# Convolution of two batches moved into the attention steps, with reordered steps and native silu, in a one-core conv, attention and routed-FFN kernel

## The chip, the cores and the metric

One NeuronCore of a Trainium2 chip runs the whole block. The metric is device microseconds of one execution, from the kernel's first to its last work on the core with what the launch adds around it; lower is better. All data are float32.

## What is computed

The reference takes x of shape (4, 128, 16, 16): 4 batches (images), 128 channels, 256 positions. In its essentials:

```python
xf = group_norm(x, 32 groups)                    # per batch and group of 4 channels
q, k, v = Wq xf + bq, Wk xf + bk, Wv xf + bv     # 250, 250, 128 channels
x = x + v @ sigmoid(q.T @ k)                     # the "convolution", per batch
t = tokens(x)                                    # 4 * 256 tokens of 128
t = t + attention(layer_norm(t))                 # 8 heads of 16, within a batch, softmax
z = layer_norm(t)
w = top-4-of-16 softmax shares of z @ gate_w + routing_bias
t = t + swiglu(z, sw1, sw2, sw3) + sum over e of w[e] * swiglu(z, w1[e], w2[e], w3[e])
```

with swiglu(z) = (silu(z @ w1) * (z @ w2)) @ w3 and 1365 hidden channels. The result goes back to (4, 128, 16, 16).

## The kernel before, in words

The work of each engine is written out by hand in program order, one block for each engine (SP line 234, GpSimd 319, ScalarE 450, VectorE 588, TensorE 887), and ordered across engines by semaphores alone. An engine that waits holds up everything behind it in its own order. `P` is 128; `B` is 4 batches of `N` = 256 positions; `NT` is 8 tiles of 128 tokens, two to a batch (`TPB`).

**Front.** SP loads x in one DMA (line 242), then Wq and Wk (243, 244) and the other weights; ACT's queue loads bias rows (452 to 455). Group norm takes a sum over x on VectorE (599), a matmul with a group matrix (890), the centred x (607), squares on ScalarE (462), a second matmul (906), the power -0.5 on GpSimd (350) and a scaling (620). TensorE transposes Wq and Wk (894, 896), brings the bias rows to partitions (901, 903) and transposes the other weights.

**Convolution.** For all four batches in turn: queries and keys (924, 926), copied out with their bias by ScalarE (468, 470); values and scores (`conv_scores`, 930); sigmoid on ScalarE (531); the outputs with x added (`conv_outputs`, 941); the tokens copied out with their layer-norm statistics on VectorE (`tokens`, 662; `norm_tokens`, 668). Each batch has its own two PSUM banks (`CA`, `CB`, 68 and 69).

**Attention.** For each batch, `norm_T`, `queries_keys` and `values` (951, 962, 968) make queries, keys and values; ScalarE scales the first two into `QZ` and `KM` (483, 485). Then come eight steps, one per tile i (loops at 1117 for TensorE, 803 VectorE, 536 ScalarE). A step takes `logits` (1030), `maxima` of them on VectorE (695), their transposes (`max_T`, 1042), `shifted` queries (704), the transposed logits (`logits_T`, 1051), `probs` as exp on ScalarE (493), `attend` (1062), `divide` (707), `project` (1081), and the residual with a layer norm (`residual`, 715; `norm`, 722). Step i computes logits and maxima of tile i + 1 and routes tile i - 1: `norm_tile_T`, `gate`, `route`, `prefixes`, `places`, `shares`; GpSimd then scatters the tile's rows by expert in four indirect DMAs (`scatter`, 373). Logits and transposed logits share four PSUM banks, `lg`.

**Fillers.** Steps 2 to 6 (`FFN_AT`, line 47) also do the shared swiglu of one earlier tile, tile i - 2, in six pieces: `filler_up` (995; five pieces with two 128-wide chunks of sb1 and sb2 each, the sixth with one of 85), `filler_tanh` on ScalarE (502), `filler_hidden` on VectorE as two passes (764, 765), since silu(a) is taken as a * (1 + tanh(a/2)) / 2, and `filler_downs` (1009), which runs in the step after. Two PSUM banks (`FG`) and two tanh buffers alternate, so piece f waits for VectorE to be done with piece f - 2:

```python
                if f >= 2:
                    pe.wait_ge(d_fh, f - 1)
```

**After the steps.** The shared swiglu of tiles 5 and 6 runs while the last scatters land (`shared_up`, `shared_downs`, from 1164); then comes a dynamic loop over the experts' slots of 128 rows (1184 to 1203), 41 of them here, with weights loaded by SP four experts ahead; then the shared tile 7 and the transposed output.

Of the kernel before, what the change touches and what calls it, by code (L numbers as in the profile page):

```python
# [12 lines left out]
P = 128  # L13
# [7 lines left out]
def hybrid_block_kernel(nc, x, Wq, bq, Wk, bk, Wv, bv, qkv_w, qkv_b, o_w, o_b,  # L21
# [25 lines left out]
    FFN_AT = {2: 0, 3: 1, 4: 2, 5: 3, 6: 4}  # L47
# [9 lines left out]
    with ExitStack() as ctx:  # L57
# [10 lines left out]
        CA = [bank[4], bank[2], bank[0], bank[6]]  # L68
        CB = [bank[5], bank[3], bank[1], bank[7]]

        FG, QB = bank[4:6], bank[5]
# [22 lines left out]
        table_out = sb("table_out", [P, 1])  # L94
# [15 lines left out]
        xc = sb("xc", [C, B, N])  # L110
        gn = xc
        stat = sb("stat", [C, 5, B])
        KTm = sb("KTm", [C, 2, HEADS, N])

        qc, kc = (KTm[0:OC, k, :, :].rearrange("p (b k) n -> p b k n", b=B) for k in range(2))
        QZ, KM = (KTm[:, 0, 4 * k:4 * k + 4, :].rearrange("p (b g) n -> p b g n", b=2) for k in range(2))
        QN = KTm[:, 1, 0:2, :].rearrange("p i (g q) -> p i g q", g=2)
        conv_out = sb("conv_out", [P, B * TPB * (C + N)])
        vT = conv_out[:, 0:B * TPB * C].rearrange("p (b t c) -> p b t c", b=B, t=TPB)
        alpha = conv_out[:, B * TPB * C:].rearrange("p (b t n) -> p b t n", b=B, t=TPB)  # L120
# [12 lines left out]
        PTs = sb("PTs", [P, 2, STRIPS, PARITIES * TPB, P])  # L133
        rs, valsT = sb("rs", [C, 2, P]), sb("valsT", [C, 2, P])
        th = sb("th", [P, 2, 2 * P])
        hs = conv_out[:, 0:2 * (FULL + 1) * P].rearrange("p (i k q) -> p i k q", i=2, k=FULL + 1)
# [38 lines left out]
        s_x, s_wqk, s_wts, s_brow, s_bias = sem("x_loaded"), sem("query_key_weights"), sem("front_weights"), sem("bias_rows"), sem("broadcast_biases")  # L175
# [13 lines left out]
        p_w, p_gm = sem("pe_weightsT"), sem("pe_group_stats")  # L189
# [9 lines left out]
        a_sq, a_qk, a_al = sem("act_squares"), sem("act_conv_qk"), sem("act_alpha")  # L199
        a_lnT, a_k, a_p, a_th = sem("act_lnT"), sem("act_qk"), sem("act_probs"), sem("act_tanh")  # L200
# [4 lines left out]
        d_w, d_sum, d_gn, d_v = sem("dve_weightsT"), sem("dve_sums"), sem("dve_gn"), sem("dve_conv_v")  # L205
        d_xc, d_var = sem("dve_centred"), sem("dve_variance")
# [7 lines left out]
        N_WTS, N_ROWS, N_BIAS = 4, 3, 4  # L214


        def step_items(i):

            batches = {}
            if i % 2 == 1 and i + 3 < NT:  # L220
                batches["lnT"] = (i + 3) // 2
# [1025 lines left out]
```

## Time and profile before

| what | value |
|---|---|
| time, median of 3 runs | 514.45 us (513.82 to 516.05) |
| the profiled execution, its own time | 516.56 us |
| its span, first to last instruction | 514.8 us |
| TensorE busy, share of the span | 473.7 us, 92% |
| VectorE, ScalarE, GpSimd busy | 201.4, 148.3, 139.8 us |
| mean granted clock of TensorE | 0.97 |

The profile is of one execution. PE is TensorE's matmul work, PEld its weight loads, DVE VectorE, ACT ScalarE, POOL GpSimd; a queue has a q at the end (SPq). L924 is line 924. A float32 matmul shows as two instructions. The profile's clock is a share of full speed, 1.00 for 2.4 GHz and 0.50 for 1.2; a busy TensorE is not one at its peak, as the ends of matmuls are modelled.

### The profile page before, as it was taken

To read this page: it belongs to the slowest core of one execution; us is meant where nothing else is said; L and a number is where in the kernel's file an instruction comes from. 1 tells how busy PE (TensorE), PEld (TensorE's weight loads), DVE (VectorE), ACT (ScalarE), POOL (GpSimd) and SP (SyncE) were. 2 spreads that over 40 slices of the span, in tenths; PEclk is the share of its full clock that TensorE was granted. 3 is DMA by queue.
4 is the path that set the end of the run, shared out by engine and by line. 5 is a ranking of instruction groups with operands and counts; after the bars stand their busy time and mean duration, and the time that the engine had idled before them with its cause. 6 is when DMAs were issued, how large, how long until landed. Compare 5 with 4: busy or idle time off the path is not lost.

```text
span 514.8 us, 12481 instructions
## 1 busy us (share of the span) xinstructions
PE 473.7 (92%) x4487; PEld 450.3 (87%) x4488; DVE 201.4 (39%) x562; ACT 148.3 (29%) x344; POOL 139.8 (27%) x331
## 2 busy tenths in 40 slices
PE   4996778998996999999999999999999999999997
PEld 4884566877885889999999999999999999999996
DVE  3244547766874322332332233233233323233322
ACT  2524323343323222232232223223223222213221
POOL 5216021331233502223132222123322222232230
PEclk9996769999999799999999999999999999999999
DMA  4999900000000101161611117966111658811103
GB/s 124 414 380 354 343 23 17 23 22 6 18 23 22 36 17 16 21 175 21 178 21 21 15 25 225 283 175 191 20 20 15 183 175 264 255 26 17 19 10 88
DMA packets 48198, 55.08 MB, mean 107 GB/s; under 512 B 4371, under 2 KB 42798, under 8 KB 47662
## 3 DMA queue, kind: packets, MB, share of 16 engines
q1 hardware_dynamic: 41224, 49.93, 29.9%
q0 software_dynamic: 6928, 4.82, 6.8%
q8 instruction: 16, 0.26, 0.2%
q14 instruction: 8, 0.07, 0.0%
q10 hardware_dynamic: 22, 0.00, 0.0%
HBM read 40.29 MB, written 14.45 MB: 106 GB/s over the span
## 4 chain that ended last, share of the span: by engine, by line
PE 67%; DMA 17%; DVE 8%; issue 4%; POOL 1%; ACT 1%; POOLq 0%; SPq 0%; DVEq 0%
PE bank L985 16%; DMA sums_by_token<-yout,row_u 14%; PE lg L978 10%; PE lg L979 10%; PE bank L978 4%; PE bank L979 4%; PE bank L1078 3%; PE bank L1017 2%; PE lg L1039 2%; PE lg L1059 2%; PE bank L1005 2%; PE bank L1006 2%; DMA xin<-rows_by_expert 1%; DMA wk_raw<-in_L_conv_Wk_dram 1%; PE bank L965 1%
## 5 line engine op out<-in xcount | busy, mean ns | idle before, releaser
L978 PE MATMUL lg<-xT,wb 128*128 128x128 f32 x656 | 127.2, 275 | 1.1 <-ACT xT L563 1.1
L979 PE MATMUL lg<-xT,wb 128*128 128x128 f32 x656 | 126.8, 275 | 0.0
L522 ACT ACTIVATE silu<-lg 128x512 f32<-128x512 f32 x88 | 52.6, 597 | 225.5 <-PE lg L979 225.5
L985 PE MATMUL bank<-wb,hid 128*128 128x128 f32 (+1 forms) x902 | 107.5, 275 | 0.0
L775 DVE TENSOR_TENSOR hid<-silu,lg 128x512 f32<-128x512 f32 x88 | 60.1, 687 | 118.6 <-ACT silu L522 114.1
L985 PEld LDWEIGHTS bank<-wb,hid 128*128 128x128 f32 (+1 forms) x902 | 103.9, 192 | 0.0
L978 PEld LDWEIGHTS lg<-xT,wb 128*128 128x128 f32 x656 | 99.5, 192 | 1.6 <-ACT xT L563 1.3
L979 PEld LDWEIGHTS lg<-xT,wb 128*128 128x128 f32 x656 | 99.5, 192 | 0.0
L436 POOL DMA_INDIRECT sums_by_token<-yout,row_u x41 | 64.2, 1565 | 86.8 <-DVE yout L876 78.7
L876 DVE TENSOR_SCALAR yout<-bank,w_cur 128x128 f32<-128x128 f32 x41 | 14.4, 351 | 106.0 <-PE bank L985 60.9
L979 PE MATMUL bank<-xT,wb 128*128 128x128 f32 (+1 forms) x246 | 47.4, 274 | 0.0
L978 PE MATMUL bank<-xT,wb 128*128 128x128 f32 (+1 forms) x246 | 47.4, 274 | 0.0
L378 POOL DMA_INDIRECT rows_by_expert<-zk,rows_u x32 | 31.4, 980 | 42.1 <-issue 42.1
L443 POOL COPY w_cur<-next_f 128x1 f32<-128x1 f32 x41 | 7.5, 183 | 121.1 <-DMA sums_by_token<-yout,row_u 121.1
L978 PEld LDWEIGHTS bank<-xT,wb 128*128 128x128 f32 (+1 forms) x246 | 35.7, 180 | 0.0
L979 PEld LDWEIGHTS bank<-xT,wb 128*128 128x128 f32 (+1 forms) x246 | 35.7, 179 | 0.0
L522 ACT ACTIVATE silu<-bank 128x256 f32<-128x256 f32 x88 | 29.0, 329 | 16.2 <-PE bank L979 14.0
L1005 PE MATMUL bank<-xa,sb 128*128 128x128 f32 (+1 forms) x110 | 23.5, 295 | 7.1 <-DVE conv_out L765 4.4
L350 POOL TENSOR_TENSOR rstd<-veps,minus_half 128x1 f32<-128x1 f32 (+1 forms) x12 | 7.4, 616 | 75.9 <-DVE veps L657 75.9
L775 DVE TENSOR_TENSOR hid<-silu,bank 128x256 f32<-128x256 f32 x88 | 27.0, 348 | 0.0
L695 DVE TENSOR_REDUCE mx<-lg 128x4 f32<-128x1024 f32 x16 | 18.9, 1222 | 19.1 <-PE lg L1039 19.1
L1005 PEld LDWEIGHTS bank<-xa,sb 128*128 128x128 f32 (+1 forms) x110 | 16.2, 187 | 10.4 <-DVE conv_out L765 6.7
(206 smaller groups left out, 548.5 us busy)
## 6 DMA issues: line engine op xcount, KB each, us to landing
wb<-in_L_ffn_w_dram SPq DMA_DIRECT2D x32, 682.5 KB
wb<-in_L_ffn_w_dram SPq DMA_DIRECT2D x16, 640.0 KB
rows_by_expert<-zk SPq DMA_DIRECT2D x4, 2080.0 KB, 13.4
xin<-rows_by_expert SPq DMA_DIRECT2D x42, 65.0 KB, 1.8
sb<-in_L_ffn_sw_dram SPq DMA_DIRECT2D x2, 682.5 KB
wb<-in_L_ffn_w_dram SPq DMA_DIRECT2D x16, 42.5 KB
sums_by_token<-yout,row_u POOLq DMA_INDIRECT x41, 3.3
sb<-in_L_ffn_sw_dram SPq DMA_DIRECT2D x1, 640.0 KB
```

The lines of the kernel that those rows point to most:

```text
L378: pool.indirect_dma_start(xs[:, :], bass.IndirectOffsetOnAxis(ap=rows_u[:, i, k:k + 1], axis=0), zk[:, i, k, :], None).then_inc(s_scat, 16)
L436: pool.indirect_dma_start(ys[:, :], bass.IndirectOffsetOnAxis(ap=row_u[:, 0:1], axis=0), yout[:], None, compute_op=ALU.add).then_inc(s_yst ...
L522: return act.activation(silu[0:rows, chunks[0]:chunks[-1] + 1, :].rearrange("p k t -> p (k t)"), GA[k][0:rows, :], ACT.Silu)
L695: ins = dve.tensor_reduce(mx[:, i % 2, g, HD * (1 - g)::SW], lg[:, :, g * N:(g + 1) * N], AX_X, ALU.max)
L775: return dve.tensor_mul(hid[0:rows, lo:hi, :].rearrange("p k t -> p (k t)"), silu[0:rows, lo:hi, :].rearrange("p k t -> p (k t)"), GB[k][0 ...
L876: dve.tensor_scalar(yout[:], YP[:, 0:C], w_cur[:, 0:1], None, ALU.mult).then_inc(d_y, 1)
L978: pe.matmul(GA[k][0:rows, at:at + P], u1[:, c0:c0 + rows], rhs, start=True, stop=True)
L979: ins = pe.matmul(GB[k][0:rows, at:at + P], u2[:, c0:c0 + rows], rhs, start=True, stop=True)
L985: ins = pe.matmul(YP[:, 0:C], hid[0:rows, c, :], dn[0:rows, c, :], start=(c == 0), stop=(c == FULL))
L1005: pe.matmul(FG[f % 2][0:rows, at:at + P], sb1[:, c0:c0 + rows], zT[:, j, :], start=True, stop=True)
L1006: ins = pe.matmul(FG[f % 2][0:rows, 2 * P + at:3 * P + at], sb2[:, c0:c0 + rows], zT[:, j, :], start=True, stop=True)
L1078: ins = pe.matmul(to[rows, :], of[:, g, t, rows], PTs[:, i % 2, s, g * TPB + t, :], start=(g == t == 0), stop=(g == t == 1))
```

## The change

- The convolution of batches 2 and 3 leaves the front. Its pieces (queries, keys, values, scores, outputs, tokens, token norms) stand in attention steps 0 to 3, between the attention's own operations. All four batches share banks 4 and 5 now (batch 1 has 2 and 3).
- The group norm takes mean and variance of a channel from bn_stats and bn_aggr, one matmul for both sums, and is done by pairs of batches. x comes in four DMAs; Wq and Wk are loaded from ACT's queue.
- The copies of Wq's transpose, of keys and the scaling of the first keys are divided anew between ScalarE and VectorE.
- sigmoid(s) becomes (1 + tanh(s/2)) with a factor 0.5 in the values.
- The eight steps are written out: 0 to 2 by hand, 3 to 7 in a loop. Routing is spread over more steps (`prefixes`, `places`, `shares` of tile i - 2 in step i).
- The fillers move from steps 2 to 6 to steps 3 to 7, and all but their first piece stand together at the end of a step. They use ScalarE's Silu, with a table load ahead of and behind the pieces of a step, each with a dummy activation of one element, and one multiply on VectorE.
- `PTs` and `hs` have one buffer instead of two; the buffers that shared memory with the convolution's are their own.

The diff, cut to its core ("..." marks what is left out):

```diff
-    FFN_AT = {2: 0, 3: 1, 4: 2, 5: 3, 6: 4}
+    FFN_AT = {3: 0, 4: 1, 5: 2, 6: 3, 7: 4}
+    FRONT = 2
...
-        CA = [bank[4], bank[2], bank[0], bank[6]]
-        CB = [bank[5], bank[3], bank[1], bank[7]]
+        QA, QB = bank[4], bank[5]
+        CA, CB = [QA, bank[2], QA, QA], [QB, bank[3], QB, QB]
+        VB = [bank[6][:, 128:384], QB[:, 0:256], QB[:, 0:256], QB[:, 0:256]]
...
-            sp.dma_start(xa[:], x_c).then_inc(s_x, 16)
-            sp.dma_start(wq_raw[:], Wq.rearrange("(k p) c -> p k c", k=2)).then_inc(s_wqk, 16)
-            sp.dma_start(wk_raw[:], Wk.rearrange("(k p) c -> p k c", k=2)).then_inc(s_wqk, 16)
+            for b in range(B):
+                sp.dma_start(xa[:, b, :], x_c[:, b, :]).then_inc(s_x[b], 16)
...
+            norm_tile(0)
+            norm_batch(2)
+            residual_bias([2], 3)
+            norm_tile(1)
+            pool.wait_ge(d_tag, 1)
+            scatter(0)
+            norm_tile(2)
+            scatter(1)
+            norm_batch(3)
+            norm_tile(3)
+            residual_bias([3], 4)
+            scatter(2)
+            for i in range(4, NT):
+                norm_tile(i)
+                scatter(i - 1)
...
+            act.dma_start(wq_raw[:], Wq.rearrange("(k p) c -> p k c", k=2)).then_inc(s_wqk, 16)
+            act.dma_start(wk_raw[:], Wk.rearrange("(k p) c -> p k c", k=2)).then_inc(s_wqk, 16)
             act.dma_start(b_rows[:, 0:O], bq.unsqueeze(0)).then_inc(s_brow, 16)
...
+            def conv_alpha(b):
+                act.wait_ge(p_s, b + 1)
+                if b >= 2:
+                    act.wait_ge(p_x1, b - 1)
+                to = alpha[:, b % 2, :, :].rearrange("p t n -> p (t n)")
+                act.activation(to, CA[b][:, :], ACT.Tanh, scale=0.5).then_inc(a_th, 1)
+                act.wait_ge(a_th, b + 1)
+                act.activation(to, to, ACT.Copy, bias=1.0).then_inc(a_al, 1)
...
             def probs(i):
                 act.wait_ge(p_lt, i + 1)
-                if i >= 2:
-                    act.wait_ge(p_o, i - 1)
+                if i:
+                    act.wait_ge(p_o, i)
...
+            for i in range(3, NT):
+                f = NS * FFN_AT[i]
+                probs(i)
+                if i == 3:
+                    conv_alpha(3)
+                if i == 4:
+                    norm_T(3)
+                shares(i - 2)
+                if i == 4:
+                    norm_tile_T(i - 1)
+                    queries_keys(3)
+                act.activation(table_out[:, 2 * i:2 * i + 1], group_mean[:, 0:1], ACT.Silu)
+                if i != 4:
+                    filler_silu(f)
+                    norm_tile_T(i - 1)
+                rows_copied(i - 1)
+                if i == 4:
+                    filler_silu(f)
+                for m in range(1, NS):
+                    filler_silu(f + m)
+                act.activation(table_out[:, 2 * i + 1:2 * i + 2], group_mean[:, 0:1], ACT.Exp)
...
+            def group_stats(h):
+                for b in (2 * h, 2 * h + 1):
+                    dve.wait_ge(s_x[b], 16)
+                    ins = dve.bn_stats(gst[:, b, :], xa[:, b, :])
+                link(ins)
+                for b in (2 * h, 2 * h + 1):
+                    ins = dve.bn_aggr(gmv[:, b, :], gst[:, b, :])
...
             def filler_hidden(f):
...
-                link(dve.scalar_tensor_tensor(out=to, in0=th[0:rows, f % 2, 0:w], scalar=1.0, in1=FG[f % 2][0:rows, 0:w], op0=ALU.add, op1=ALU.mult))
-                dve.scalar_tensor_tensor(out=to, in0=to, scalar=0.5, in1=FG[f % 2][0:rows, 2 * P:2 * P + w], op0=ALU.mult, op1=ALU.mult).then_inc(d_fh, 1)
+                dve.tensor_mul(hs[0:rows, SMALL[m][0]:SMALL[m][-1] + 1, :].rearrange("p k t -> p (k t)"), fsilu[0:rows, f % 2, 0:w],
+                               FG[f % 2][0:rows, 2 * P:2 * P + w]).then_inc(d_fh, 1)
...
+            for i in range(3, NT):
+                f = NS * FFN_AT[i]
+                if i == 3:
+                    residual(2)
+                    conv_values(3)
+                    norm(2)
+                else:
+                    filler_sum(FFN_AT[i - 1])
+                places(i - 2)
+                shares(i - 2)
+                if i + 1 < NT:
+                    maxima(i + 1)
+                if i != 4:
+                    filler_hidden(f)
+                if i + 1 < NT:
+                    shifted(i + 1)
+                if i == 3:
+                    tokens(3)
+                if i == 4:
+                    values(3)
+                    filler_hidden(f)
+                filler_hidden(f + 1)
+                divide(i)
+                filler_hidden(f + 2)
+                gate(i - 1)
+                filler_hidden(f + 3)
+                filler_hidden(f + 4)
+                residual(i)
+                filler_hidden(f + 5)
+                route(i - 1)
+                norm(i)
+                if i == 3:
+                    norm_tokens(3)
...
+            conv_in(0)
+            conv_in(1)
...
+            conv_values(0)
+            conv_scores(0)
+            conv_values(1)
+            conv_scores(1)
+            conv_outputs(0)
+            conv_outputs(1)
+            norm_T(0)
+            queries_keys(0)
+            logits(0)
+            values(0)
+            norm_T(1)
+            queries_keys(1)
+            max_T(0)
+            values(1)
+            logits_T(0)
+            pe.wait_ge(d_gn, 3)
+            conv_queries(2)
+            pe.wait_ge(d_V, 2)
+            conv_keys(2)
+            logits(1)
+            attend(0)
+            conv_values(2)
+            max_T(1)
+            conv_scores(2)
+            logits_T(1)
+            project(0)
+            conv_outputs(2)
+            logits(2)
+            attend(1)
+            norm_tile_T(0)
+            max_T(2)
+            gate(0)
+            logits_T(2)
+            project(1)
+            norm_T(2)
+            logits(3)
+            prefixes(0)
+            queries_keys(2)
+            norm_tile_T(1)
+            attend(2)
+            max_T(3)
+            gate(1)
+            values(2)
+            pe.wait_ge(d_gn, 4)
+            conv_queries(3)
+            pe.wait_ge(d_V, 3)
+            conv_keys(3)
+            for i in range(3, NT):
+                f = NS * FFN_AT[i]
+                logits_T(i)
+                if i == 3:
+                    project(2)
+                    conv_values(3)
+                    conv_scores(3)
+                else:
+                    filler_downs(FFN_AT[i - 1])
+                if i == 4:
+                    norm_T(3)
+                if i + 1 < NT:
+                    logits(i + 1)
+                prefixes(i - 2)
+                if i == 3:
+                    pe.wait_ge(s_swl, 64)
+                    pe.wait_ge(a_th, 4)
+                if i == 4:
+                    queries_keys(3)
+                else:
+                    filler_up(f)
+                norm_tile_T(i - 1)
+                attend(i)
+                if i == 3:
+                    conv_outputs(3)
+                if i == 4:
+                    values(3)
+                if i + 1 < NT:
+                    max_T(i + 1)
+                if i == 3:
+                    pe.wait_ge(d_t, 4)
+                if i == 4:
+                    filler_up(f)
+                    pe.wait_ge(d_V, 4)
+                filler_up(f + 1)
+                filler_up(f + 2)
+                gate(i - 1)
+                filler_up(f + 3)
+                filler_up(f + 4)
+                project(i)
+                filler_up(f + 5)
```

## Rows read from the trace of the kernel before

**Rows 1.** The page: the chain that ended last, shares of the span by engine.

```profile
PE 67%; DMA 17%; DVE 8%; issue 4%; POOL 1%; ACT 1%; POOLq 0%; SPq 0%; DVEq 0%
```

**Rows 2.** Busy time by stretch: length, PE, PEld, DVE, ACT, POOL, clock, DMA share, GB/s.

```profile
0.00:13.45 13.45, 5.93 (x26) 5.18 (x27) 4.35 (x16) 3.21 (x11) 7.11 (x16) 1.00 0.48 138
13.45:41.64 28.19, 25.39 (x134) 22.21 (x135) 11.88 (x54) 12.26 (x26) 5.41 (x13) 1.00 1.00 388
41.64:47.47 5.83, 3.00 (x24) 2.01 (x24) 3.31 (x7) 0.89 (x2) 5.77 (x79) 0.63 1.08 362
47.47:72.58 25.11, 19.19 (x250) 14.39 (x250) 12.22 (x34) 7.89 (x12) 2.10 (x22) 0.70 0.73 243
72.58:90.21 17.63, 15.40 (x177) 12.59 (x176) 11.01 (x37) 6.67 (x14) 4.67 (x5) 0.87 0.06 17
90.21:124.17 33.96, 30.06 (x393) 26.13 (x392) 23.80 (x77) 12.34 (x27) 8.95 (x10) 1.00 0.06 17
124.17:154.30 30.13, 28.23 (x382) 24.77 (x382) 23.10 (x73) 10.02 (x22) 8.94 (x10) 1.00 0.06 20
154.30:166.42 12.12, 7.31 (x129) 6.40 (x129) 6.36 (x29) 3.54 (x8) 4.47 (x5) 0.98 0.08 23
166.42:188.01 21.59, 19.48 (x141) 18.96 (x142) 7.42 (x27) 6.11 (x13) 8.04 (x10) 0.85 0.09 29
188.01:514.80 326.79, 319.69 (x2845) 317.69 (x2845) 97.97 (x212) 85.43 (x211) 84.37 (x164) 1.00 0.38 97
```

**Rows 3.** The timeline of the front: start, length, engine, line; what ended idle time.

```profile
4.54 1.22 DVE L599 TENSOR_REDUCE stat<-xa 128x4 f32<-128x1024 f32 x1 [4.44 <-DMA xa<-in_x_dram]
...
7.46 0.65 PE L894 MATMUL lg<-ident,wq_raw 125*128 125x125 f32 x2 [0.99 <-DMA wk_raw<-in_L_conv_Wk_dram]
...
10.16 0.99 PE L903 MATMUL bank<-ones,b_rows 1*128 1x1 f32 x4
...
13.45 2.07 PE L924 MATMUL bank<-xc,wqT 128*125 128x256 f32 x4 [0.61 <-DVE xc L620]
...
19.86 1.03 PE L924 MATMUL lg<-xc,wqT 128*125 128x256 f32 x4
```

**Rows 4.** The chain of waits in order of time, in the front.

```profile
28.27 1.73 PE lg L937 x8
...
39.56 1.02 ACT KTm L483 x2
```

**Rows 5.** The same view, step 6 of the attention.

```profile
139.24 1.10 PE lg L1059 x32
140.60 2.46 PE bank L1017 x22
143.06 1.08 PE lg L1039 x16
145.44 1.89 PE bank L1078 x64
```

**Rows 6.** Groups by line and shape, 0 to 215 us: busy us, mean ns, idle.

```profile
L695 DVE TENSOR_REDUCE mx<-lg 128x4 f32<-128x1024 f32 x16 | 18.9, 1222 | 19.1 <-PE lg L1039 19.1
L493 ACT ACTIVATE PTs<-lg 128x2048 f32<-128x2048 f32 x8 | 15.0, 1877 | 15.2 <-PE lg L1059 15.2
...
L765 DVE SCALAR_TENSOR_TENSOR conv_out<-conv_out,bank 128x256 f32<-128x256 f32 x25 | 10.5, 421 | 0.9
...
L775 DVE TENSOR_TENSOR hid<-silu,bank 128x256 f32<-128x256 f32 x5 | 2.1, 419 | 0.0
```

**Rows 7.** The timeline of step 6: first matmuls of the fourth and fifth pieces.

```profile
149.94 0.49 PE L1005 MATMUL bank<-xa,sb 128*128 128x128 f32 x2 [0.18 <-DVE conv_out L765]
...
151.65 0.49 PE L1005 MATMUL bank<-xa,sb 128*128 128x128 f32 x2 [0.56 <-DVE conv_out L765]
```

**Rows 8.** The timeline of ScalarE around its first sigmoid.

```profile
25.10 1.28 ACT L531 ACT_TABLE_LOAD   x1
...
26.39 0.60 ACT L531 ACTIVATE conv_out<-bank 128x512 f32<-128x512 f32 x1
```

More of the change, by code:

```diff
@@ L214, in hybrid_block_kernel @@
         N_WTS, N_ROWS, N_BIAS = 4, 3, 4
[L217 to L221, printed above, removed]
-            if i % 2 == 0 and i + 2 < NT:
-                batches["qk"] = i // 2 + 1
-            return batches
+        NORMS = ["gn0", "gn1", "ln0", "ln1", "tile0", "ln2", "tile1", "tile2", "ln3"] + [f"tile{i}" for i in range(3, NT)]
+        norm_no = {name: n + 1 for n, name in enumerate(NORMS)}
         block = ctx.enter_context(nc.Block())
@@ L501, in filler_tanh @@
                 rows, w = CHUNKS[SMALL[m][0]][1], len(SMALL[m]) * P
[L502 removed]
+                act.activation(fsilu[0:rows, f % 2, 0:w], FG[f % 2][0:rows, 0:w], ACT.Silu).then_inc(a_fs, 1)
             def rows_copied(i):
@@ L527, in shared @@
                     silu_of(k).then_inc(a_ssilu, 1)
-            for b in range(B):
-                act.wait_ge(p_s, b + 1)
-                act.activation(alpha[:, b, :, :].rearrange("p t n -> p (t n)"), CA[b][:, :], ACT.Sigmoid).then_inc(a_al, 1)
+            act.wait_ge(d_w, 1)
+            conv_qk(0)
+            conv_qk(1)
+            conv_alpha(0)
+            conv_alpha(1)
             norm_T(0)
@@ L672, in norm_tokens, with keys @@
                 ins.then_inc(d_ln, 1)
+            def keys(b):
+                dve.wait_ge(d_sb, 1)
+                dve.wait_ge(p_qkT, b + 1)
+                for g in range(PARITIES):
+                    ins = dve.tensor_scalar(KM[:, b % 2, g, :], QB[:, 0:N], qk_scale[:, 2 + g:3 + g], qk_bias[:, 2 + g:3 + g], ALU.mult, ALU.add)
+                ins.then_inc(d_km, 1)
             def values(b):
@@ L800, in _ @@
+            tokens(1)
+            norm_tokens(0)
+            norm_tokens(1)
+            keys(0)
             maxima(0)
+            shifted(0)
             values(0)
-            shifted(0)
-            for i in range(NT):
-                at = step_items(i)
-                f = NS * FFN_AT[i] if i in FFN_AT else None
-                if i - 1 in FFN_AT:
+            values(1)
+            maxima(1)
+            shifted(1)
+            conv_values(2)
+            divide(0)
+            residual(0)
@@ new lines, in _ @@
+            tokens(2)
+            norm(0)
+            maxima(2)
+            shifted(2)
+            norm_tokens(2)
+            gate(0)
+            divide(1)
+            route(0)
+            dve.wait_ge(s_zero, 16 * CLEARS)
+            dve.wait_ge(g_const, 5)
+            link(dve.reduce_sum(rows_below[:], before[:], AX_X))
+            dve.scalar_tensor_tensor(out=zk[:, :, :, C], in0=rows_below[:].unsqueeze(2).broadcast_to([P, NT, TOPK]), scalar=-1.0,
+                                     in1=row_base2[:], op0=ALU.mult, op1=ALU.add).then_inc(d_tag, 1)
```

444 lines of the change are left out of this document (215 added, 229 removed).

## The prediction

> **What bounds the kernel now.** I read the chain of waits by engine first, then busy time by stretch, then single rows of the timeline. The chain lies on TensorE for 67% of the span, with 17% on DMAs and 8% on VectorE [rows 1]: what counts is when TensorE runs, how fast, and what it waits for. The stretches [rows 2] tell three parts apart. From 188.01 us to the end the experts run: 326.79 us, TensorE busy for 319.69, clock 1.00. The change edits nothing there, and nothing that sets its length. The attention steps and what leads to them, 41.64 to 166.42, have TensorE idle in every stretch, most in the last step (7.31 busy of 12.12), and the granted clock at 0.63 and 0.70 in the two stretches after 41.64. The front takes 13.45 us before the first convolution matmul and 28.19 for four batches of convolution.
>
> The clock has its two levels here: a mean of 0.70 is a mix of 2.4 and 1.2 GHz, and the low level came after TensorE had been busy in 3.00 of 5.83 us [rows 2]. The first convolution matmuls also took 2.07 us where later ones of the same form took 1.03 [rows 3], though the clock row reads 1.00 there; I go by the durations.
>
> **The sum, in nine terms.** Unless a row is named, small pieces are estimates from durations of the same view.
>
> *Start, -3.4 us.* TensorE's first transposes wait until 7.46 for Wk's load, the bias matmuls end at 11.15, and only then come a second statistics matmul, the power on GpSimd and the scaling, up to 13.45 [rows 3]. After it, bn_stats needs one statistics matmul, which runs ahead of the weights' arrival, and normalising is done before the bias matmuls end. The loads of Wq and Wk move from SP's queue, behind x, to the head of ACT's. If Wk still lands when it did, convolution starts at 11.15: a gain of 2.3. If it lands as early as all of x did, before 4.54 [rows 3], the gain is 5.2. I take 10.0, nearer the first, since the same bytes share the same DMA engines. On ACT's queue the bias rows now stand behind two more issues, and the x pieces push Wv and what follows on SP back by one issue: both are covered by the bias matmuls. ACT's Square passes and a table load for them go, but were beside other work.
>
> *Front, -8.2 us (28.19 to 20.0).* Two batches fewer: per batch 1.73 us of scores [rows 4], about 1.8 of queries and keys (two passes of 1.03, overlapped [rows 3]) and 0.45 of values, twice: -7.9. The token norms of batches 0 and 1 no longer wait behind the outputs of 2 and 3: -1.6. The first keys are scaled on VectorE beside ACT's queries, which takes ACT's 1.02 us [rows 4] off: -0.9. Back come five weight transposes and three copies that moved into this stretch: +2.2. sigmoid becomes tanh and an add of 1 on ACT, 0.6 us more; the other batch's scores cover it for batch 0 and outputs of batch 0 for batch 1. From the first logits to the first transposed logits I leave 5.83 at 6.0 (+0.2): values of batch 1 now wait there for ACT's queries and keys.
>
> *Steps 0 and 1, -5.5 us (25.11 to 19.6).* A tile's attention is 5.5 us of TensorE at full clock: 1.10, 1.08 and 1.89 [rows 5] and some 1.4 of transposes, projection, gate and prefixes. A batch's convolution is 5.2. Work: 2 x 5.5 + 5.2 = 16.2; 2.5 for a slow clock in the first 6 us, as the stretch has now; 0.9 of waits. The pieces stand where TensorE waited for probs (1.877 on ACT [rows 6]) and for the maxima (two of 1.222 on VectorE). If the clock stays low through steps 0 to 2, it is 9 us worse.
>
> *Step 2, -4.7 us (17.63 to 12.9).* It loses its shared tile (now from step 3 on) and gets batch 2's queries, keys and values and the first matmuls of batch 3's convolution, 9.1 us of TensorE. VectorE sets the end: two divides, routing, two layer norms, maxima and values are 11.7 us in order, plus 1.2 until its first input.
>
> *Steps 3 and 4, -1.2 us (33.96 to 32.8).* Step 3: attention 5.5, rest of convolution 3.5, five full and one small up-pieces 5.0, waits 2.4, for the second piece's bank is free only after the tokens of batch 3 are copied out. Step 4: 5.5 + 1.8 for queries, keys, values + 5.0 + 2.46 of down [rows 5] + 1.6 of waits.
>
> *Steps 5 and 6, -1.1 us (30.13 to 29.0); step 7, +4.7 (12.12 to 16.8).* Work is 5.5 + 5.0 + 2.46 = 13.0, and the steps now take 15.07, 2.1 of it waits. Each up-piece hands a bank to ACT, VectorE and back. VectorE now does two passes per piece of 0.42 us each [rows 6], and the rows show the fifth piece starting 1.71 us after the fourth, 0.56 of it a wait for the second pass [rows 7]. After it, one multiply of 0.419 is left (the shared tiles' row of the same form [rows 6]), and routing stands behind the last piece instead of among them: a piece each 1.0 to 1.1 us. But maxima now stand behind places and shares, whose prefixes stand behind the next logits, so the first piece after them starts at 9.4 of the step (logits done 4.85, prefixes 0.55, places and shares 1.15, two maxima 2.44, transposes 0.4), and the step takes 9.4 + 5.1 = 14.5. Step 7 gets a filler it did not have: 11.6 of work, 0.8 of waits, its own downs 2.46, and 2.0 to the gate.
>
> *From the last gate to the first expert slot, -3.4 us (21.59 to 18.2).* That stretch starts at a clock of 0.85 on average, after the idle step 7 [rows 2]. With step 7 filled the shared up matmuls should run at the high level. GpSimd's two last scatters shift with it.
>
> *ACT tables.* Ten table loads are new. One load took 1.28 us, and the activation behind it started 0.01 us after its end [rows 8]. The Silu load of a step lies beside downs, logits and prefixes; the Exp load, with its dummy 1.5 us, delays probs by 0.6, to 1.8 to 3.7 us of the step, which is when the downs end and the next logits want the bank. So both cost nothing, with no slack left. The Trainium skill (ScalarE: Activation LUTs, "What ACT_TABLE_LOAD costs") charges each switch 2.66 us, the load and a drain of about 1.38 on top; rows 8 show the load and no drain. By the page the sum would be some 6.5 us smaller.
>
> *Queues.* GpSimd's statistics powers now stand among scatters of 5.1 us a tile in an order by hand; each is due half a step after the scatter ahead of it ends. SP has no new wait after the front. The added semaphore waits in ACT's and VectorE's order (tokens of 2 and 3, conv_alpha ahead of probs 1) are in the step terms.
>
> Sum: -3.4 - 8.2 + 0.2 - 5.5 - 4.7 - 1.2 - 1.1 + 4.7 - 3.4 = -22.6. A chain worked out piece by piece leaves out small waits; I set 0.5 us for each of nine stretches against it, 4.5, and take -18.1. The profiled execution took 516.56 us (span 514.8), so 498.5; it stood 2.1 above the median of the three runs, 514.45, so **496.4 us**.
>
> **Rivals.** A difference under 0.5% (2.6 us) is about what a measurement of this kernel can't tell from none.
> (a) *The clock stays low* through steps 0 to 2: +9, 505.4 us. For it: 0.63 and 0.70 there now, after an underused front [rows 2]. Against: the convolution pieces fill just those gaps. Chance 0.13.
> (b) *Every table switch costs twice its row*, so that in steps 4 to 7 and at the end the next logits wait 1.3 us for probs: +6.5, 502.9 us. Rows 8 speak against it, on one load. It is the drain of the Trainium skill's page. Chance 0.08.
> (c) *Slower: the five clustered up-pieces of a step go one by one.* Place: behind the maxima, where all but the first piece now stand. If a piece starts only when the one before has been multiplied, it takes matmuls, silu, multiply and handovers in series, 2.0 us, where rows 7 have 1.71, instead of 1.02: 4.9 us a step, 24 in five steps, 520 us. It decides from a spacing of about 1.75 us. For it: rows 7. Against: there are two banks, and that spacing has two passes and routing in it. Chance 0.07.
> (d) *The pieces are not hidden*: 10.4 us of convolution of batches 2 and 3 and their ACT passes (5.8) simply lengthen steps 0 to 3: 512.6 us, no difference that can be told. Chance 0.06.
>
> **Numbers.** The forecast, a gain of 12 to 25, has the remaining 0.66. Faster: 0.66 + 0.13 + 0.08 = 0.87; same 0.06; slower 0.07. The range runs from 489 (an early Wk, no unseen waits) to 508 (a low clock and some of the waits): it holds (a), (b) and nearly all of the forecast, and leaves out (c), (d) and tails.
>
> **What would show it.** First convolution matmul near 10 us; first logits near 30; steps 0 and 1 near 20 us together with a clock above 0.70; up-pieces 1.0 to 1.1 us apart in steps 5 and 6; ten table loads of 1.28 us, each activation right behind; first expert matmul near 170; about 327 us after it. It is wrong if the spacing of the pieces stays at 1.75 or more, if logits wait for probs by more than half a us in each step, or if the first expert matmul comes after 180.

## The result and the profile after

The changed kernel takes 500.67 us at the median (497.74 to 502.31, four runs), the kernel before, on the same chip, 514.13: a ratio of 0.9718 with an interval of 0.9687 to 0.9749, 13.5 us less. Forecast were 496.4 us and a gain of 18. The profiled runs alone, one of each kernel, went from 516.56 to 497.74 us, 18.8 less where 18.1 had been worked out. Why the medians lie closer together than the profiles is the first thing to explain: the changed kernel's own runs spread, and with them their mean granted clock, 0.99 in the 497.74 us run, 0.986 in the one of 499.68 and 0.976 in the other two.

First the page of the changed kernel, the busy row of each engine and the chain that ended last:

```profile
PE 463.4 (93%) x4487; PEld 441.8 (89%) x4488; DVE 194.9 (39%) x547; ACT 158.4 (32%) x353; POOL 140.5 (28%) x332
...
PE 70%; DMA 14%; DVE 7%; issue 4%; ACT 3%; POOL 1%; POOLq 0%; SPq 0%; DVEq 0%; ACTq 0%
```

TensorE has 70% of the chain, where it had 67 [rows 1]; its busy time fell by 10 us, from 473.7, though the block's matmuls are nearly the same: they took less time, as fewer of them ran at half clock (compare the clock column below with [rows 2]). The stretches between the same events as before, columns as in [rows 2]:

```profile
0.00:10.96 10.96, 4.04 (x18) 3.75 (x19) 4.23 (x16) 1.87 (x4) 8.27 (x21) 1.00 0.48 121
10.96:32.13 21.17, 16.66 (x78) 13.48 (x78) 11.89 (x50) 5.53 (x11) 6.42 (x59) 0.93 0.98 411
32.13:40.57 8.44, 6.17 (x32) 4.41 (x33) 3.31 (x7) 2.31 (x5) 1.92 (x44) 0.70 1.03 345
40.57:58.78 18.21, 16.78 (x266) 13.54 (x265) 10.52 (x26) 7.22 (x10) 1.28 (x2) 0.94 1.07 356
58.78:71.72 12.94, 10.02 (x143) 7.34 (x142) 10.34 (x40) 5.04 (x10) 5.53 (x7) 1.00 0.44 142
71.72:104.71 32.99, 30.82 (x393) 26.91 (x393) 20.07 (x65) 18.92 (x38) 10.53 (x13) 1.00 0.05 18
104.71:133.44 28.73, 27.25 (x380) 24.49 (x379) 18.78 (x61) 15.76 (x30) 8.95 (x10) 1.00 0.06 20
133.44:150.58 17.14, 15.50 (x200) 14.37 (x199) 10.32 (x45) 9.86 (x20) 5.04 (x6) 1.00 0.06 18
150.58:168.40 17.82, 16.42 (x141) 15.90 (x142) 7.72 (x29) 6.38 (x15) 8.04 (x10) 1.00 0.11 35
168.40:495.90 327.50, 319.73 (x2845) 317.62 (x2845) 97.76 (x212) 85.50 (x211) 84.48 (x165) 1.00 0.36 97
```

Read it row against row with [rows 2]. Steps 0 to 2 (fourth and fifth row) gave 11.6 us; step 7 (eighth) took 5.0 back for the shared tile that it now holds; the last row did not change beyond 0.7. One row went the wrong way: from the first logits to the first transposed logits it is 8.44 us, after 5.83, and it has the lowest clock.

Then the timeline of step 5, from the switch of ScalarE's table to the pieces behind the maxima:

```profile
105.11 1.28 ACT L604 ACT_TABLE_LOAD   x1
...
106.40 0.20 ACT L604 ACTIVATE table_out<-group_mean 128x1 f32<-128x1 f32 x1
106.51 1.86 ACT L522 ACTIVATE PTs<-lg 128x2048 f32<-128x2048 f32 x1
...
108.52 1.15 PE L1160 MATMUL lg<-KM,QZ 32*128 32x256 f32 x16
...
113.84 0.39 PE L1124 MATMUL bank<-xa,sb 128*128 128x128 f32 x2
...
118.57 0.38 PE L1124 MATMUL bank<-xa,sb 128*85 128x128 f32 x2
```

The load takes 1.28 us, and the dummy starts 0.01 behind its end, as in [rows 8]. Probs end at 108.37 and the next logits start at 108.52, with no idle time noted before them: TensorE had just ended its downs. From the second piece to the sixth it is 4.73 us, 1.18 a piece, where the fourth and fifth were 1.71 apart [rows 7].

### The profile page after: what moved, and what is told of

Read it like the earlier page. It is cut to its first block, busy times and chain, and to the rows that moved or that the text cites. A ratio compares the mean times of both kernels' runs of the same rounds, so it can differ in the third digit from the quotient of the medians.

```text
span 495.9 us, 12500 instructions
## 1 busy us (share of the span) xinstructions
PE 463.4 (93%) x4487; PEld 441.8 (89%) x4488; DVE 194.9 (39%) x547; ACT 158.4 (32%) x353; POOL 140.5 (28%) x332
## 4 chain that ended last, share of the span: by engine, by line
PE 70%; DMA 14%; DVE 7%; issue 4%; ACT 3%; POOL 1%; POOLq 0%; SPq 0%; DVEq 0%; ACTq 0%
PE bank L1104 17%; DMA sums_by_token<-yout,row_u 13%; PE lg L1097 12%; PE lg L1098 12%; PE bank L1097 4%; PE bank L1098 4%; PE bank L1135 3%; PE lg L1160 2%; PE lg L1182 2%; PE bank L1124 2%; DVE mx L768 1%; PE bank L1125 1%; DVE rs L785 1%; PE bank L1202 1%; DMA xin<-rows_by_expert 1%
## 5 line engine op out<-in xcount | busy, mean ns | idle before, releaser
L1124 PE MATMUL bank<-xa,sb 128*128 128x128 f32 (+1 forms) x110 | 22.9, 290 | 2.8 <-DVE hs L836 1.8
L768 DVE TENSOR_REDUCE mx<-lg 128x4 f32<-128x1024 f32 x16 | 18.8, 1218 | 6.8 <-PE lg L1160 6.8
L1125 PE MATMUL bank<-xa,sb 128*128 128x128 f32 (+1 forms) x110 | 21.2, 275 | 0.0
```

The source lines that it names most:

```text
L768: ins = dve.tensor_reduce(mx[:, i % 2, g, HD * (1 - g)::SW], lg[:, :, g * N:(g + 1) * N], AX_X, ALU.max)
L1124: pe.matmul(FG[f % 2][0:rows, at:at + P], sb1[:, c0:c0 + rows], zT[:, j, :], start=True, stop=True)
L1125: ins = pe.matmul(FG[f % 2][0:rows, 2 * P + at:3 * P + at], sb2[:, c0:c0 + rows], zT[:, j, :], start=True, stop=True)
```

## The experiments

Ratios are to the kernel before on the same chip (515.5 to 516.0 us there). The changed kernel itself ran once more with the last three runs below.

| run | median us | ratio, interval |
|---|---|---|
| the changed kernel again (e9) | 499.24 | 0.9706 (0.9678 to 0.9735) |
| no table loads (e1) | 498.93 | 0.9672 (0.9648 to 0.9697) |
| loads twice (e2) | 517.25 | 1.0018 (0.9993 to 1.0043) |
| pieces by tanh (e3) | 506.53 | 0.9799 (0.9754 to 0.9843) |
| pieces one by one (e4) | 520.89 | 1.0103 (1.0055 to 1.0151) |
| no convolution of batches 2, 3 (e5) | 481.16 | 0.9337 (0.9295 to 0.9379) |
| zero rows later (e6) | 499.62 | 0.9702 (0.9653 to 0.9751) |
| extra matmuls in the waits (e7) | 493.94 | 0.9577 (0.9533 to 0.9620) |
| one pass ahead of the maxima (e8) | 498.57 | 0.9665 (0.9616 to 0.9715) |
| kernel before, extra matmuls (e10) | 508.35 | 0.9868 (0.9844 to 0.9892) |
| e6, e7 and e8 together (e11) | 492.49 | 0.9575 (0.9547 to 0.9604) |
| e11 and extra matmuls at the start (e12) | 494.12 | 0.9596 (0.9572 to 0.9619) |

**What a table load costs (e1, e2).** In e1 the loads go, and the function changes with them:

```diff
-                act.activation(table_out[:, 2 * i:2 * i + 1], group_mean[:, 0:1], ACT.Silu)
...
-                act.activation(table_out[:, 2 * i + 1:2 * i + 2], group_mean[:, 0:1], ACT.Exp)
...
-                act.activation(fsilu[0:rows, f % 2, 0:w], FG[f % 2][0:rows, 0:w], ACT.Silu).then_inc(a_fs, 1)
+                act.activation(fsilu[0:rows, f % 2, 0:w], FG[f % 2][0:rows, 0:w], ACT.Tanh).then_inc(a_fs, 1)
```

> The pieces of the shared swiglu take tanh in place of silu (so that product is another function), which sits in the same table as exp; the ten table loads with their dummies are gone, one pass per piece stays. Theory (loads lie beside the downs, the next logits wait for the downs and not for probs): time within 0.5 us of the changed kernel, steps 5 and 6 together 28.7 us. Rival (b), a switch costs more than its row: 2 to 6.5 us less, steps 5 and 6 one to three us shorter.

Steps 5 and 6 of e1, the same columns:

```profile
106.29:134.96 28.67, 27.19 (x380) 24.44 (x379) 18.75 (x61) 10.03 (x22) 8.95 (x10) 1.00 0.06 20
```

ScalarE loses 5.7 us of work over the two steps (15.76 to 10.03), and they take 28.67 us instead of 28.73; steps 3, 4 and 7 too have their old lengths within 0.06 us. The median lies some 2 us under the changed kernel's by the ratios, which would suit the low end of (b), but the intervals meet, the profiled run of e1 is itself 1 us longer than that of the changed kernel, and all four runs of e1 had a clock of 0.986, none the 0.976 of the changed kernel's longest. The theory holds, by the steps in which the loads stand.

e2 adds a second switch behind the last piece of each step:

```diff
                 act.activation(table_out[:, 2 * i + 1:2 * i + 2], group_mean[:, 0:1], ACT.Exp)
+                act.activation(table_out[:, 2 * (NT + i):2 * (NT + i) + 1], group_mean[:, 0:1], ACT.Silu)
+                act.activation(table_out[:, 2 * (NT + i) + 1:2 * (NT + i) + 2], group_mean[:, 0:1], ACT.Exp)
```

> Behind the last piece of steps 3 to 7 the table is switched to silu and back once more: two loads of 1.28 and two dummies of 0.2, 3.0 us of ScalarE ahead of probs. Theory (the Exp load has only 0.1 to 0.2 us of slack): the next logits wait 2.8 us longer for probs in four steps, 11 us in all, 0 to 3 more behind step 7: 11 to 14 us slower. Rival (b), each switch 2.66: 20 us or more slower. Rival, the loads have slack of 1.5 or more: under 6 us slower.

Its timeline around the loads in front of step 5:

```profile
111.44 1.28 ACT L604 ACT_TABLE_LOAD   x1
...
115.74 0.20 ACT L606 ACTIVATE table_out<-group_mean 128x1 f32<-128x1 f32 x1
115.85 1.86 ACT L522 ACTIVATE PTs<-lg 128x2048 f32<-128x2048 f32 x1
...
117.85 1.15 PE L1162 MATMUL lg<-KM,QZ 32*128 32x256 f32 x16 [2.98 <-ACT PTs L522]
```

Three switches with their dummies take 4.41 us (111.44 to 115.85), 1.47 each: the load, 0.2 of dummy, nothing more. The Trainium skill (ScalarE: Activation LUTs, "What ACT_TABLE_LOAD costs") has 2.66 us for a switch, 1.38 of it a drain; these rows show the load of that page and no drain. The logits wait 2.98 us for probs here and 2.67 in the step before, as the theory has it. (b) had priced a switch at twice its row, and no row shows that. Still the kernel is 16 us slower than the changed one, 2 above the 14 that was expected. Steps 4, 5 and 6 grew by 5.5, 4.2 and 5.7 us, not by 2.8. The window over steps 5 and 6 has the rest:

```profile
111.04:149.66 38.62, 32.02 (x380) 28.35 (x379) 18.76 (x61) 21.69 (x38) 8.95 (x10) 0.87 0.05 15
```

The same 380 matmul instructions are 32.02 us busy instead of 27.25, at a clock of 0.87. A stall of TensorE was followed by matmuls at the low level: of the 9.9 us that the two steps grew, 5.1 are added idle time and 4.8 slower matmuls.

**What sets the spacing of the pieces (e3, e4).** e3 takes the pieces back to tanh and two VectorE passes (`ACT.Tanh, scale=0.5`, no loads):

```diff
-                dve.tensor_mul(hs[0:rows, SMALL[m][0]:SMALL[m][-1] + 1, :].rearrange("p k t -> p (k t)"), fsilu[0:rows, f % 2, 0:w],
-                               FG[f % 2][0:rows, 2 * P:2 * P + w]).then_inc(d_fh, 1)
+                to = hs[0:rows, SMALL[m][0]:SMALL[m][-1] + 1, :].rearrange("p k t -> p (k t)")
+                link(dve.scalar_tensor_tensor(out=to, in0=fsilu[0:rows, f % 2, 0:w], scalar=1.0, in1=FG[f % 2][0:rows, 0:w], op0=ALU.add, op1=ALU.mult))
+                dve.scalar_tensor_tensor(out=to, in0=to, scalar=0.5, in1=FG[f % 2][0:rows, 2 * P:2 * P + w], op0=ALU.mult, op1=ALU.mult).then_inc(d_fh, 1)
```

> The pieces as the kernel before computes them, tanh(a/2) and two VectorE passes, in the new order; no table loads. Theory (VectorE's hand-back sets the spacing): pieces 1.6 to 1.7 us apart instead of 1.2, about 2 us a step, 8 to 10 us slower. Rival, the order alone made the gain and native silu only replaced passes beside other work: under 2 us slower.

Second and sixth piece of step 5 in its timeline, and steps 5 and 6 in a window:

```profile
120.54 0.39 PE L1123 MATMUL bank<-xa,sb 128*128 128x128 f32 x2
...
126.17 0.38 PE L1123 MATMUL bank<-xa,sb 128*85 128x128 f32 x2
```

```profile
111.45:141.95 30.50, 27.38 (x379) 24.45 (x378) 23.18 (x73) 10.03 (x22) 8.94 (x10) 1.00 0.06 19
```

5.63 us for four spacings, 1.41 each: more than 1.18, less than the 1.6 expected. A step is 0.9 longer, though VectorE has 2.2 more to do in it, and the whole 4 to 5 us by the ratios, not 8 to 10. Theory and rival both missed; the one multiply is worth half of what was thought. That the two banks hide part of the second pass would explain it, but no run shows this apart. Of the gain of 13.5 us native silu has 4 to 5; the other parts of the change, not told apart here, have the rest. The profile of e3 is 10 us longer than that of the changed kernel, and 3.3 of that lie in step 2, ahead of all that e3 changes:

```profile
59.79:76.06 16.27, 14.31 (x142) 10.42 (x141) 10.34 (x40) 5.03 (x10) 5.53 (x7) 0.69 0.31 98
```

The changed kernel took 12.94 us for this step, at 1.00. This execution of e3 had a mean clock of 0.976, as the two longest runs of the changed kernel had; that those lost their time in the same step is likely, but none of them was profiled.

e4 makes rival (c) happen:

```diff
-                if f >= 2:
-                    pe.wait_ge(d_fh, f - 1)
+                if f >= 1:
+                    pe.wait_ge(d_fh, f)
```

> A piece waits until the piece before it has been multiplied, instead of the one before that. This is rival (c) made to happen. Theory: spacing 2.0 us (matmuls 1.0, silu 0.5, multiply 0.5), 0.8 more in each of four spacings and some at the first piece: 3.3 to 4.5 a step, 16 to 22 us slower. Rival, pieces are in series already: under 3 us slower.

```profile
124.45 0.49 PE L1124 MATMUL bank<-xa,sb 128*128 128x128 f32 x2
...
126.54 0.49 PE L1124 MATMUL bank<-xa,sb 128*128 128x128 f32 x2 [0.93 <-DVE hs L836]
...
128.62 0.49 PE L1124 MATMUL bank<-xa,sb 128*128 128x128 f32 x2 [0.80 <-DVE hs L836]
```

In its timeline the pieces of step 5 stand 2.08 to 2.09 us apart, each behind the multiply of the one before, and the kernel takes 520.89 us, 20 more than the changed one, as the theory has it. The rival had the spacing right, 2.0 us, and its price of 24 us a little high. What it needed was that a piece waits for the one just before it; with two banks it waits for the one before that.

**Whether the convolution pieces are hidden (e5).** The matmuls of queries, keys, values, scores and outputs of batches 2 and 3 are left out with their passes on ScalarE and VectorE; the core of the edit:

```diff
-            pe.wait_ge(d_gn, 3)
-            conv_queries(2)
-            pe.wait_ge(d_V, 2)
-            conv_keys(2)
             logits(1)
             attend(0)
-            conv_values(2)
             max_T(1)
-            conv_scores(2)
```

> The convolution of batches 2 and 3 is left out (their x goes on unchanged as tokens): 10.4 us of TensorE at full clock and ScalarE's and VectorE's passes for it. Theory (the pieces fill waits): 2 to 6 us less, most of it in steps 2 and 3, and a lower clock in steps 0 and 1. Rival (d), nothing hidden: 10 to 14 us less.

The 481.16 us must not be compared: with other tokens the routing fills 39 slots of experts instead of 41. The path to the first slot can be: it starts at 166.24 us instead of 168.40, 2.2 earlier, for 10.4 us of TensorE left out. 1.3 of the 2.2 lie in the front, where nothing is left out, and where e9 (below) has them too. Its steps 0 and 1, step 2 and step 3:

```profile
39.23:57.74 18.51, 13.79 (x239) 10.78 (x238) 10.19 (x25) 4.54 (x4) 1.28 (x2) 0.76 1.08 363
57.74:68.10 10.36, 8.02 (x134) 6.07 (x134) 7.94 (x28) 5.03 (x10) 4.22 (x6) 1.00 0.65 207
68.10:86.33 18.23, 15.34 (x175) 13.11 (x174) 11.35 (x40) 6.23 (x12) 6.51 (x8) 0.81 0.07 23
```

Steps 0 and 1 take 18.51 us without the pieces, at a clock of 0.76. With them they took 18.21 at 0.94, and 19.68 at 0.86 in a second profile of the changed kernel (e9). Step 3 is longer without them (18.23 after 16.73), at 0.81. Only step 2 is clearly shorter, by 2.6 us. So (d) falls, since it wanted over 10 us, and the pieces do two things in steps 0, 1 and 3: they use the waits, and the clock is higher with them.

**The stall in the front (e6).** Two rows of the changed kernel's start were not foreseen:

```profile
2.99 3.56 POOL L339 MEMSET zk<- 128x4160 f32 x1
...
5.46 1.11 DVE L658 COPY gsum<-gmv 128x2 f32<-128x2 f32 x1
5.54 1.03 DVE L659 TENSOR_TENSOR gsum<-gmv 128x2 f32<-128x2 f32 x1
...
6.92 0.56 PE L1005 MATMUL lg<-gsum,group_mean 128*128 128x4 f32 x2 [6.92 <-DVE gsum L660]
...
10.96 2.07 PE L1027 MATMUL bank<-gn,wqT 128*125 128x256 f32 x4
```

A copy of two columns lasts until 6.57, just past the end of GpSimd's memset at 6.55; the same copy for the other batches takes 0.17. e6 moves the memset and the lane passes that need it:

```diff
-            pool.memset(zeros, 0.0).then_inc(g_zero, 1)
...
             ins.then_inc(g_const, 1)
+            pool.memset(zeros, 0.0).then_inc(g_zero, 1)
             norm_groups(1)
```

> GpSimd's 3.56 us memset of the zero rows goes from 2.99 us to behind its small memsets (about 12 us), with VectorE's two lane passes behind it. Theory (that memset held VectorE's small copy at 5.46 for 1.1 us until its end): the copy takes 0.2, the statistics matmul starts near 6.0 instead of 6.9, the first convolution matmul near 10.1 instead of 11.0, and the time falls by 0.5 to 1.0 us; VectorE's copies during the new place are stretched instead. Rival (the copy waits for something else): the copy still takes 1.1 us and the time is the same.

```profile
5.65 0.17 DVE L658 COPY gsum<-gmv 128x2 f32<-128x2 f32 x1
...
6.22 0.56 PE L1005 MATMUL lg<-gsum,group_mean 128*128 128x4 f32 x2 [6.22 <-DVE gsum L660]
...
10.27 2.07 PE L1027 MATMUL bank<-gn,wqT 128*125 128x256 f32 x4
...
11.37 3.56 POOL L372 MEMSET zk<- 128x4160 f32 x1
```

The copy takes 0.17, and convolution starts 0.69 earlier. The memset held it. The Trainium skill (SBUF — State Buffer, "SBUF: two separate sides") says that VectorE and GpSimd share a pair of ports that one instruction locks for its whole length; the rows agree, and show also that not every pass is held: bn_stats beside the memset took 0.43 as ever. No VectorE pass was stretched in the memset's new place, which the expectation had wrong: VectorE stood idle for 2.8 of its 3.56 us. The whole time did not move beyond its scatter, and 0.6 of the 0.7 us is gone by the first logits (32.00 after 32.13). That point moves by more than this between executions of one kernel, to 30.83 in e9.

**The clock (e7, e10).** In the changed kernel TensorE idles from 26.0 to 27.98 us, and the matmuls from 28.89 on take twice their time:

```profile
27.98 0.44 PE L1068 MATMUL bank<-ident,ln 128*128 128x128 f32 x2 [2.03 <-DVE ln L726]
28.89 2.04 PE L1083 MATMUL bank<-lnT,qkvT 128*128 128x256 f32 x4 [0.46 <-ACT lnT L502]
32.13 2.09 PE L1160 MATMUL lg<-KM,QZ 32*128 32x256 f32 x16 [1.21 <-ACT QZ L511]
...
36.26 1.13 PE L1083 MATMUL bank<-lnT,qkvT 128*128 128x256 f32 x4 [0.46 <-ACT lnT L502]
...
39.42 1.22 PE L1090 MATMUL bank<-qkvT,lnT 128*128 128x128 f32 x4 [1.80 <-ACT KM L514]
```

e7 puts matmuls without use (`busy`: ident times 512 columns of x, into a free bank) in these waits:

```diff
             conv_outputs(1)
+            busy(2, bank[1])
             norm_T(0)
             queries_keys(0)
+            busy(1, bank[1])
             logits(0)
...
             max_T(0)
+            busy(1, bank[1])
             values(1)
```

> Four matmuls without use (128x512 columns each) stand in TensorE's waits: two ahead of the first token transposes, one ahead of the first logits, one ahead of the values of batch 1. Theory (the clock falls because TensorE idles at 26 to 28 and 30 to 32 us): clock 1.00 through 28 to 43, first logits and first transposed logits take 1.15 instead of 2.09 each, the time falls by 2 to 4.5 us. Rival (the fall has another cause): clock still near 0.5 there, the time the same or up to 3 us longer, as the extra matmuls delay the real ones.

```profile
31.76 1.15 PE L1160 MATMUL lg<-KM,QZ 32*128 32x256 f32 x16 [0.35 <-ACT QZ L511]
...
34.23 1.13 PE L1083 MATMUL bank<-lnT,qkvT 128*128 128x256 f32 x4 [0.46 <-ACT lnT L502]
...
37.38 0.71 PE L1090 MATMUL bank<-qkvT,lnT 128*128 128x128 f32 x4 [0.70 <-ACT KM L514]
38.02 1.17 PE L1182 MATMUL lg<-QN,KM 32*128 32x128 f32 x32
```

In its timeline first logits and first transposed logits take 1.15 and 1.17 us instead of 2.09 each, and the stretch from one to the other 6.26 instead of 8.44. The wait for the keys of batch 1 reads 0.70 instead of 1.80, but only because a matmul without use now fills the rest: from the query and key matmuls of batch 1 to its values it is 3.15 us (34.23 to 37.38) after 3.16 (36.26 to 39.42). What the stretch lost is the slow matmuls: logits, values, transposes. The time is 493.94 us, some 7 less than the changed kernel and more than the 4.5 expected, all four runs between 493.4 and 494.3 at a clock of 1.00. The profile of the changed kernel was its fastest run: against that one the gain is 3.5, as expected; the other runs had more low clock to lose.

e10 does the same for the kernel before, with 128x128 matmuls (six ahead of the first logits, eight ahead of `norm_T(1)`, three ahead of `project` in steps 0 and 1 and thirteen more in step 1).

> The kernel before, with matmuls without use (128x128, two to eight in a place) in TensorE's waits from the first logits to the end of step 1. Its rows at the low clock after 47 us are some 18 us of TensorE at half speed. Theory: clock near 1.00 to step 2, 5 to 9 us less (506 to 511); the changed kernel with the same help (493.9) stays 13 to 16 us ahead, so its gain is order and work, not clock. Rival (the gain is mostly clock): 502 us or less. Rival (the waits have other causes): within 2 us of the kernel before.

Steps 0 and 1 of that kernel, to hold against 25.11 us at a clock of 0.70 [rows 2]:

```profile
45.80:66.14 20.34, 17.53 (x288) 14.59 (x288) 12.12 (x34) 7.99 (x12) 2.61 (x35) 1.00 0.98 322
```

508.35 us, 7 less than before. The changed kernel with the same help is 14 to 15 us ahead (493.94, or 0.9577 against 0.9868). The theory holds: the gain of the change as a whole is not the clock's, though single terms of it are.

**Late maxima (e8).** VectorE idles 1.38 us in step 5 until the prefixes are there, and does places and shares ahead of the maxima. e8 leaves only the first of those passes there:

```diff
                 places(i - 2)
-                shares(i - 2)
                 if i + 1 < NT:
                     maxima(i + 1)
+                places_end(i - 2)
+                shares(i - 2)
```

> In steps 3 to 6 only the first of the four small VectorE passes of places and shares stands ahead of the maxima; the other four follow. Theory (maxima are 0.4 us late for TensorE): 0.4 us less in each of four steps, 1.0 to 1.8 us less. Rival (the next wait, for the pieces' multiplies, takes over): within 0.5 us.

Steps 5 and 6 take 27.83 us instead of 28.73, 0.45 each. Steps 3 and 4 stay at 16.73 and 16.25, so about half of the 0.4 us in each of four steps is there. The median alone does not tell it from the changed kernel.

**Together (e9, e11, e12).**

> The changed kernel once more, beside the three that follow. Theory (its runs differ by where the clock is low): 499 to 502 us, runs spread over 2 to 4 us, granted clock 0.976 to 0.99 and lower in the longer runs.

498.47 to 503.04 us in six runs, a little wider than expected; the longest has the lowest clock, 0.976, the shortest the highest, 0.99, as expected. Its profile is a second one of the changed kernel. Front, and steps 0 and 1, in it:

```profile
10.97:30.83 19.86, 15.17 (x78) 12.50 (x78) 11.87 (x50) 5.53 (x11) 5.52 (x31) 1.00 0.98 413
...
39.23:58.91 19.68, 18.32 (x267) 14.60 (x266) 10.52 (x26) 7.22 (x10) 1.28 (x2) 0.86 1.08 360
```

The same program has its slow matmuls later here: the queries and keys of batch 0 take 1.13 us instead of 2.04, the convolution queries of batch 2 2.07 instead of 1.13. The front is 1.3 us shorter than in the first profile, steps 0 and 1 are 1.5 longer, and the stretch between them has 8.40 us again. From step 2 on, every step is within 0.02 us of the first profile.

> The changed kernel with three edits of the runs before together: the four matmuls in TensorE's waits, the one pass ahead of the maxima, the zero rows' memset later. Theory (the gains are in different places and add): 493.9 less 0.9 less 0.2 to 0.7, 492.3 to 492.8 us. Rival (the later waits take them back): 493.5 us or more.

492.49 us, 6.7 less than the changed kernel beside it; four of six runs lie between 492.0 and 492.5 at 1.00, two at 495.6 and 0.99. It has the lowest median of all versions, and beats both kernels. Against e7 alone the ratios tell no difference (0.9575 and 0.9577); the profiled spans do, 490.7 after 492.4 us.

> As the run before, and seven 128x128 matmuls without use ahead of the first statistics matmul, where TensorE waits from 3 to 6 us. Theory (the first convolution matmuls are slow because TensorE did almost nothing before them): the first query matmuls take 1.1 us instead of 2.07 and the first keys 1.0 instead of 1.9, 1 to 2 us less than the run before. Rival (the light bias matmuls in between let the clock stay low): still 2.07, the same time within 0.5 us.

The timeline of its start:

```profile
2.98 3.29 PE L1015 MATMUL lg<-ident 128*128 128x128 f32 x14 [2.98 <-POOL ident L325]
...
6.57 0.43 PE L1019 MATMUL lg<-ident,wq_raw 125*128 125x125 f32 x2
...
7.80 1.03 PE L1027 MATMUL bank<-ones,b_rows 1*125 1x1 f32 x8 [0.58 <-DMA b_rows<-in_L_attn_qkv_b_dram]
...
9.20 1.82 PE L1034 MATMUL bank<-gn,wqT 128*125 128x256 f32 x4
```

Seven matmuls take 0.47 each, half speed (0.25 each for six of the same form in e10); then transposes and bias matmuls are faster (0.43 after 0.66, 1.03 after 1.83), and the first queries are slow again. Convolution starts 1.4 us earlier than in e11, and one run took 490.97 us, the shortest of all; but the other five took 493.3 to 496.5 at clocks of 0.986 to 0.997. What those five lost is not in the one profile. The truth lies between theory and rival: the start gained, though not by the matmuls that were meant, and the median time did not.

## Why the prediction was right, and where it was not

The third column is the pair of profiles, the fourth the same stretches of e10 and e7, where both kernels keep the high clock from the first logits to step 6.

| term | predicted | measured | both warm |
|---|---|---|---|
| start | -3.4 | -2.5 | -2.2 |
| front | -8.2 | -7.0 | -6.5 |
| first logits to transposed | +0.2 | +2.6 | +0.9 |
| steps 0 and 1 | -5.5 | -6.9 | -3.0 |
| step 2 | -4.7 | -4.7 | -3.5 |
| steps 3 and 4 | -1.2 | -1.0 | -0.9 |
| steps 5 and 6 | -1.1 | -1.4 | -1.4 |
| step 7 | +4.7 | +5.0 | +4.5 |
| last gate to first slot | -3.4 | -3.8 | -2.2 |
| experts to the end | 0 | +0.7 | +0.2 |
| sum, spans | -22.6 | -18.9 | -14.1 |

*Start.* The term rested on when Wk lands. That decided nothing: the bias matmuls end at 11.03, and they were late because VectorE's copy stood behind a GpSimd memset, 0.7 us of the 0.96 missed (e6).

*Front.* Two batches fewer is right: up to the first output matmul the stretch is 6.7 us shorter, for -5.7 set (-7.9 and +2.2). The two gains behind it, -1.6 from the token norms and -0.9 from the keys, failed: from the first output matmul to the first logits it is 9.29 us after 9.63. TensorE now waits 2.03 us for the token norms of batch 0, where outputs of other batches covered all but 0.69 before:

```profile
36.88 0.44 PE L959 MATMUL bank<-ident,ln 128*128 128x128 f32 x2 [0.69 <-DVE ln L660]
```

Low clock adds 0.9 at the end, from 28.89 on: queries and keys take 2.04 us there, 1.13 in e7 and in e9. In all the stretch is 1.2 longer than the 20.0 set, and in e9's profile, without that 0.9, it has 19.86.

*First logits to transposed logits* is the step that failed. It was left at 6.0 and took 8.44, and 8.40 in e9. The wait for ScalarE's keys was named as the price. It came, 1.80 us long, behind query and key matmuls at full speed (36.26, 1.13), and with the clock up the stretch takes 6.26 (e7), near the 6.0. The other 2.2 us are slow matmuls. The slow 2.5 us had been put into steps 0 and 1, and most of them came one stretch earlier; in the profile that stretch lost 2.4 and the steps gained 1.4 more than set. In e9's profile the steps, at 19.68, took what was set, and the stretch had lost its 2.4 all the same.

*Steps 0 to 2.* The sums hold, 18.2 and 12.9 us where 19.6 and 12.9 were set. But the -6.9 of steps 0 and 1 is only -3.0 when both kernels are warm: more than half was the clock, kept up by pieces that fill waits (0.94 and 0.86 in two profiles, after 0.70; 0.76 when they are left out, e5). The work in the waits, which the term was reasoned from, is the smaller part of it.

*Steps 3 to 7.* Within 0.4 us each term. The pieces came 1.18 apart, not 1.0 to 1.1: the divide stands among them on VectorE (passes of 0.95 and 0.29 us), and in step 5 the fifth piece waits 0.36 us for a multiply behind it.

*Tables.* "Both cost nothing, with no slack left": shown from both sides by e1 and e2.

*The last gate.* The rise of the clock from 0.85 to 1.00 in this stretch came as argued. e10 left the idle step 7 of the kernel before as it was, and has 0.88 here, so the -2.2 of the last column still holds some clock.

*The allowance* of 4.5 us stood at 3.7. It paid for a low clock between first logits and transposed logits, for the start and for the front, not for small waits everywhere. That the sum of the profiles, -18.9, came within 0.8 of the -18.1 is luck to that extent. From forecast to median 4.3 us are missing. The profiled run of the changed kernel, with its high clock of 0.99, stood 2.9 below the median of its runs; the kernel before stood 2.1 above its own when profiled, which the forecast took off. Why it did is not shown: its clock was 0.97, as in most of its runs.

*Rivals.* (a) came in part: a low clock ahead of steps 0 to 2 in the profiles of the changed kernel, and in e3's profile in step 2 itself, at a cost of 3.3 us. (b), (c) and (d) were each tried, and fell (e1 and e2, e4, e5).

## What to carry to other kernels

When work is moved into TensorE's waits, read the granted clock of each stretch beside the waits: a stall costs its own length and then the slower matmuls behind it, here about as much again. Where nothing useful fits, a few matmuls without use in a free bank were worth 7 us in either kernel. They did not always make the runs agree: e7's lie within 0.9 us, e11's, with the same matmuls, within 3.6. Before pricing a faster pass, ask what its cover is: table loads of 13 us cost nothing beside the downs, and the second pass that silu saved cost about half of its length.

## What the hardware showed that was not expected

- VectorE's copy of 128x2 took 1.11 us while GpSimd set 128x4160 to zero, and 0.17 without; bn_stats in the same time was not touched.
- The clock row reads 1.00 up to 26 us in the changed kernel, although matmuls at 10.96 took 2.07 where 1.03 is the length at full clock; with seven matmuls ahead of them (e12) the row of 9.20 to 12.52 reads 0.54 for the same slow lengths. At the start of an execution durations are the better witness.
- One stall of 2.7 to 3.0 us a step made steps longer by 4.2 to 5.7 (e2).
